# An attention stage with other PSUM banks, another engine that empties the projections, and another order of work in each unit

### Which function is being tuned?

```python
# layer 0, attention; 16 heads, NOPE = 32, ROPE = 64, V_HEAD = 32
q = concat(q_nope, rope(q_rope))                       # 96 wide, from nq = rms(x @ w_cq)
k1 = concat(k_nope, rope(x @ w_krope) / N_HEAD)        # latent keys; v1 from ckv
ks, vs = keys and values of the 64 kept tokens         # top_k(x @ w_imp)
kw, vw = keys and values of the window branch          # rope on kw
a1 = attn(q, k1, v1, causal=True)
a2 = attn(q, ks, vs, causal=False)
a3 = attn(q, kw, vw, causal=True)
out = g[:, 0] * a1 + g[:, 1] * a2 + g[:, 2] * a3       # g = softmax gate of each batch element
return concat_heads(out) @ w_proj
# x = x + attention(moe(x)); then an LSTM, a quantised linear layer, a second recurrent layer,
# a gated scan, a styled product and a mixture of 8 experts
```

### What was edited?

ScalarE alone empties a projection bank into SBUF, and VectorE rotates from that copy. The low f16 part of the rows of maxima is no longer made or used. The selected keys' values share `ps_a`, so `ps_m` has three banks instead of two. The projections and maxima have other units, and in a unit the values come ahead of the projection. The diff, cut to its core; lines that begin with # say where a part stands:

```diff
-    PV_LAG = 3
+    PV_AT = {(w + 3) % UNITS: [((w + 3) // UNITS, w)] for w in range(UNITS)}
-    USES = {0: ("q", 0), 1: ("win", 0), 2: ("max", 1), 3: ("lat", 0), 4: ("pair", 1), 5: ("sel", 0), 6: ("q", 1),
-            7: ("win", 1), 8: ("pair", 0), 9: ("lat", 1), 11: ("max", 0)}
+    USES = {0: ("q", 0), 1: ("max", 1), 2: ("win", 0), 3: ("lat", 0), 4: ("q", 1), 5: ("win", 1), 6: ("lat", 1),
+            7: ("pair", 1), 8: ("sel", 0), 9: ("pair", 0), 10: ("max", 0)}
...
-    COPY_A = {2: (-1, 1), HALF0 + PV_LAG: (0, 0)}
-    COPY_B = 3
+    MBANKS = 3
+    COPY_AT = {2: (-1, 1), 3: (-1, 2), 7: (0, 0)}
+    PV_OF = (HALF0, SEL, UNITS)
+    CLOSING = (("pair", 0), ("pair", 1), ("sel", 0))
...
-    MAX_AT = {5: (0, 3, 1), 6: (3, 5, 1), 7: (5, 7, 1), 8: (7, 9, 1), 10: (9, 13, 1), 11: (13, 17, 1), 12: (17, 21, 1),
-              0: (21, 26, 0)}
+    MAX_AT = {3: (0, 1), 5: (1, 4), 6: (4, 7), 7: (7, 10), 8: (10, 13), 9: (13, 16), 10: (16, 19), 11: (19, 22),
+              12: (22, 25), 0: (25, 26)}
...
-        ps_m = [ps(f"ps_m{j}") for j in range(2)]
-        ps_a, ps_b, ps_q = ps("ps_a"), ps("ps_b"), ps("ps_q")
+        ps_m = [ps(f"ps_m{j}") for j in range(MBANKS)]
+        ps_a, ps_q = ps("ps_a"), ps("ps_q")
...
# GpSimd
-                        pool.tensor_tensor(src[0:ROPE, :], src[0:ROPE, :], rot[j % 2][:], ALU.add).then_inc(pool_step, 1)
+                        wait_alone(pool, roped, head * NR + ROPES.index(use) + 1, passed)
+                        pool.tensor_tensor(src[0:ROPE, :], straight[j % 2][:], rot[j % 2][:], ALU.add).then_inc(pool_step, 1)
...
# ScalarE: the three copies of a head's values now all read ps_a
-                        act.mul(raw[j % 2][ROPE:QK, :], ps_q[ROPE:QK, :], QK_SCALE).then_inc(act_read, 1)
+                        rows = slice(ROPE if kind == "lat" else 0, QK)
+                        act.mul(raw[j % 2][rows, :], ps_q[rows, :], QK_SCALE).then_inc(act_read, 1)
...
# VectorE: the three passes over ps_q and the one that wrote qT_lo[MROW] are gone; after the unit's maxima:
+                def rotate(i, hd, u, use):
...
+                    wait_alone(v, act_read, head * NA + act_uses_before(u) + 1, passed)
+                    v.tensor_tensor(turn[a], x[z, :], sin[z], ALU.mult)
+                    v.tensor_tensor(turn[z], x[a, :], sin[a], ALU.mult)
+                    v.tensor_tensor(straight[j % 2][:], x[0:ROPE, :], cos, ALU.mult).then_inc(roped, 1)
...
# TensorE, use_bank
-                        wait_alone(pe, act_read, period * NA + act_uses_before(u), passed)
-                        wait_alone(pe, dve_read, period * ND + dve_uses_before(u), passed)
+                        last = sorted(USES)[use_index(u) - 1]
+                        if USES[last] in BY_ACT or isinstance(i, int):
+                            wait_alone(pe, act_read, period * NA + act_uses_before(u), passed)
+                        if USES[last] in CLOSING or isinstance(i, int):
+                            wait_alone(pe, turned, period * NF + closings_before(u), passed)
...
# TensorE, scores
-                        rows = QK if x else QKM
+                        rows = QK if x + y else QKM
...
# TensorE, row_maxima
-                        wait_alone(pe, max_read, head * NM + j - 1, passed)
-                    bank = ps_m[j % 2]
+                        wait_alone(pe, max_read, head * NM + j - (1 if j < NM % MBANKS else MBANKS - 1), passed)
+                    bank = ps_m[j % MBANKS]
...
# TensorE, times_values: the selected keys' values go to ps_a
-                                mm = pe.matmul(ps_b[(2 * h + j) * VH:(2 * h + j + 1) * VH, :], values, probs[h][0:KEEP, :],
+                                mm = pe.matmul(ps_a[(2 * h + j) * VH:(2 * h + j + 1) * VH, :], values, probs[h][0:KEEP, :],
...
# TensorE, unit: after the scores
+                    for later, w in PV_AT.get(u, ()):
+                        if there(i, hd, -later):
+                            times_values(i, hd, -later, w)
                     if u in USES:
                         use_bank(i, hd, u)
-                    if len(maxes) > 2:
-                        row_maxima(i, hd, u, maxes[2])
-                    ahead, w = (0, u - PV_LAG) if u >= PV_LAG else (-1, u - PV_LAG + UNITS)
-                    if there(i, hd, ahead):
-                        times_values(i, hd, ahead, w)
-                    for j in maxes[3:]:
+                    for j in maxes[2:]:
                         row_maxima(i, hd, u, j)
```

More of the change, by code:

```diff
@@ L740, in before_on @@
         return (0, max(x for x in same if x < c)) if c > same[0] else (-1, same[-1])
-    PV_LAG = 3
+    PV_AT = {(w + 3) % UNITS: [((w + 3) // UNITS, w)] for w in range(UNITS)}
     OWN_AT = 8
-    USES = {0: ("q", 0), 1: ("win", 0), 2: ("max", 1), 3: ("lat", 0), 4: ("pair", 1), 5: ("sel", 0), 6: ("q", 1),
-            7: ("win", 1), 8: ("pair", 0), 9: ("lat", 1), 11: ("max", 0)}
+    USES = {0: ("q", 0), 1: ("max", 1), 2: ("win", 0), 3: ("lat", 0), 4: ("q", 1), 5: ("win", 1), 6: ("lat", 1),
+            7: ("pair", 1), 8: ("sel", 0), 9: ("pair", 0), 10: ("max", 0)}
+    AT = {use: u for u, use in USES.items()}
     AHEAD = {("max", 1): 0, ("pair", 1): -1, ("sel", 0): -1, ("pair", 0): 0}
@@ L750, in attention_heads @@
     BY_ACT = [use for use in USES.values() if use[0] in ("q", "win", "lat", "max")]
-    BY_DVE = [use for use in USES.values() if use[0] != "lat"]
-    NP, NU, NA, ND = len(PIECES), len(USES), len(BY_ACT), len(BY_DVE)
-    COPY_A = {2: (-1, 1), HALF0 + PV_LAG: (0, 0)}
-    COPY_B = 3
+    ROPES = [use for use in PIECES if use[0] != "lat"]
+    NP, NU, NR, NF = len(PIECES), len(USES), len(ROPES), 3
+    NA = len(BY_ACT)
+    MBANKS = 3
+    COPY_AT = {2: (-1, 1), 3: (-1, 2), 7: (0, 0)}
+    PV_OF = (HALF0, SEL, UNITS)
+    CLOSING = (("pair", 0), ("pair", 1), ("sel", 0))
     MAXES = [(0, 2, 0)] + [(qi, kind, 0) for kind in range(2) for qi in range(4)]
@@ L783, in attention_heads @@
         rot = [sb(f"rot{j}", [ROPE, BANK]) for j in range(2)]
+        straight = [sb(f"straight{j}", [ROPE, BANK]) for j in range(2)]
         prob = [sb(f"prob{j}", [P, BANK]) for j in range(SLOTS)]
@@ L786, in attention_heads @@
         top = [sb(f"row_max{j}", [P, TQ, 3, 2]) for j in range(2)]
-        sA, sB = sb("pair_rows", [P, BANK]), sb("sel_rows", [P, BANK])
+        closed = [sb(f"closed{j}", [P, BANK]) for j in range(NF)]
         mixes = sb("mixes", [P, 2, 4, 2])
@@ L790, in attention_heads @@
         part = sb("o_part", [P, 4, 2, VH])
-        masked = [sb(f"masked{j}", [P, BANK]) for j in range(2)]
+        masked = [sb(f"masked{j}", [P, BANK]) for j in range(MBANKS)]
         ps_s = [ps(f"ps_s{j}") for j in range(BANKS)]
-        ps_m = [ps(f"ps_m{j}") for j in range(2)]
-        ps_a, ps_b, ps_q = ps("ps_a"), ps("ps_b"), ps("ps_q")
+        ps_m = [ps(f"ps_m{j}") for j in range(MBANKS)]
+        ps_a, ps_q = ps("ps_a"), ps("ps_q")
         def s_(name):
@@ L801, in attention_heads @@
         lat_hi, lat_rope, ready = s_("lat_hi"), s_("lat_rope"), s_("ready")
-        use_mm, act_read, dve_read = s_("use_mm"), s_("act_read"), s_("dve_read")
+        use_mm, act_read, turned = s_("use_mm"), s_("act_read"), s_("turned")
         made, pool_step = s_("made"), s_("pool_step")
@@ L806, in attention_heads @@
         own_ready = s_("own_ready")
-        a_copied, b_copied, fin_step = s_("a_copied"), s_("b_copied"), s_("fin_step")
+        a_copied, fin_step, roped = s_("a_copied"), s_("fin_step"), s_("roped")
         dve = s_("dve")
@@ L826, in over_heads @@
                     unit(NH // 2 - 1, hd, u)
-            for u in range(6):
+            for u in range(AT["sel", 0] + 1):
                 unit(NH // 2 - 1, 2, u)
@@ L834, in act_uses_before, with closings_before, maxima @@
             return sum(1 for w, use in USES.items() if w < u and use in BY_ACT)
-        def dve_uses_before(u):
-            return sum(1 for w, use in USES.items() if w < u and use in BY_DVE)
+        def closings_before(u):
+            return sum(1 for w, use in USES.items() if w < u and use in CLOSING)
+        def maxima(i, hd, u):
+            return list(range(*MAX_AT[u])) if u in MAX_AT and there(i, hd, 1 if u else 0) else []
         def head_of(i, hd, ahead):
@@ L858, in _ @@
                         sp.dma_start(kT[par][kind][0][MROW, :], k.max_rows[kind, :, 0:T]).then_inc(ind_in, 16)
-                last_piece = use_index(9) + 1
+                last_piece = use_index(AT["lat", 1]) + 1
                 with sp.Fori(0, NH // 2 - 1) as i:
@@ L891, in unit @@
                     src = raw[j % 2]
-                    wait_alone(pool, act_read, head * NA + act_uses_before(u) + 1, passed)
-                    if kind != "lat":
-                        wait_alone(pool, dve_read, head * ND + dve_uses_before(u) + 1, passed)
-                        pool.tensor_tensor(src[0:ROPE, :], src[0:ROPE, :], rot[j % 2][:], ALU.add).then_inc(pool_step, 1)
+                    if kind == "lat":
```

(74 more changed lines are left out.)

### What does the profiler show before the change?

One profiled execution on the slowest core, in us unless ns is written; L12 is line 12 of the kernel. 1 busy time (PEld: TensorE's weight loads), 2 busy tenths in 40 slices (PEclk: granted clock), 3 DMA queues, 4 the chain that ended last, 5 costly groups with the idle time before them and its releaser, 6 DMA issues. The chain is left out here.

```text
span 4901.8 us, 189947 instructions
## 1 busy us (share of the span) xinstructions
PE 4311.6 (88%) x75384; PEld 2987.7 (61%) x75384; DVE 3130.3 (64%) x17296; ACT 1903.9 (39%) x6735; POOL 638.4 (13%) x715
## 2 busy tenths in 40 slices
PE   8965889898879898876999999999999999997668
PEld 5622333333323333335889889888989888987346
DVE  5645555555245555544888788878878878886341
ACT  4411333333323334342444444444444444443121
POOL 0000333333033333323000000000000000000002
PEclk9986899999989999995555555555555555555769
DMA  2100000000000000010000000000000000000024
GB/s 70 35 28 7 4 4 4 3 4 2 21 3 5 2 3 2 2 46 2 4 4 4 5 4 4 4 5 4 4 5 4 4 5 4 4 4 3 14 93 114
DMA packets 52909, 66.91 MB, mean 14 GB/s; under 512 B 22185, under 2 KB 44721, under 8 KB 52110
## 3 DMA queue, kind: packets, MB, share of 16 engines
q1 hardware_dynamic: 47706, 51.51, 3.3%
q0 software_dynamic: 3072, 4.26, 0.5%
q10 hardware_dynamic: 1332, 0.02, 0.0%
HBM read 49.42 MB, written 6.36 MB: 11 GB/s over the span
## 5 line engine op out<-in xcount | busy, mean ns | idle before, releaser
L938 ACT ACTIVATE prob<-ps_s 128x512 f32<-128x512 f32 (+4 forms) x832 | 408.0, 499 | 635.7 <-PE ps_s L1154 617.8
L1616 PEld LDWEIGHTS ps_lstm<-hp,wh 128*128 128x128 f16 x12276 | 414.7, 106 | 265.1 <-DVE hp L1855 237.7
L1616 PE MATMUL ps_lstm<-hp,wh 128*128 128x2 f16 x12276 | 491.5, 167 | 92.2 <-DVE hp L1855 29.8
L1616 PE MATMUL ps_sru<-hp,wr 128*128 128x2 f16 x12276 | 469.6, 165 | 32.6 <-DVE hp L1876 32.6
L1710 ACT ACTIVATE gates<-pre 128x12 f32<-128x12 f32 x1024 | 219.2, 214 | 717.7 <-DVE pre L1754 717.7
L1622 PE MATMUL ps_sru<-hp,wr 128*128 128x4 f16 x12276 | 470.0, 166 | 3.9 <-DVE hp L1827 3.9
L1622 PE MATMUL ps_lstm<-hp,wh 128*128 128x4 f16 x12276 | 469.9, 166 | 0.0
L1616 PEld LDWEIGHTS ps_sru<-hp,wr 128*128 128x128 f16 x12276 | 406.5, 104 | 36.4 <-DVE hp L1876 36.4
L1622 PEld LDWEIGHTS ps_sru<-hp,wr 128*128 128x128 f16 x12276 | 406.5, 104 | 4.4 <-DVE hp L1827 4.4
L1622 PEld LDWEIGHTS ps_lstm<-hp,wh 128*128 128x128 f16 x12276 | 406.5, 104 | 0.0
L895 POOL TENSOR_TENSOR raw<-raw,rot 64x512 f32<-64x512 f32 x128 | 161.4, 1261 | 1466.2 <-DVE rot L1036 1455.5
(11 more groups left out here) (450 smaller groups left out, 10469.0 us busy)
## 6 DMA issues: line engine op xcount, KB each, us to landing
ex_w<-in_fc_dram SPq DMA_DIRECT2D x16, 1024.0 KB
moe_w<-in_ew_dram SPq DMA_DIRECT2D x8, 1024.0 KB, 6.0
wk<-in_w_wink_dram SPq DMA_DIRECT2D x32, 96.0 KB, 2.0
rows_scratch<-rows SPq DMA_DIRECT2D x1, 2112.0 KB, 7.8
xT<-in_xT_dram SPq DMA_DIRECT2D x2, 1024.0 KB, 9.1
moe_w<-in_sw_dram SPq DMA_DIRECT2D x2, 1024.0 KB, 9.4
x_res<-in_xT_dram SPq DMA_DIRECT2D x2, 1024.0 KB, 6.4
out_dram<-base_rows SPq DMA_DIRECT2D x1, 2048.0 KB, 7.5
```

Source lines behind the costliest of these rows:

```text
L938: act.activation(prob[SLOT_OF[c]][0:rows, 0:n], ps_s[BANK_OF[c]][0:rows, 0:n], ACT.Exp, scale=SCALE / QK_SCALE ** 2).then_inc(exp_done, 1)
L1616: pe.matmul(ps[:, s, 1, place[c], :], w2[:, q, c * P:(c + 1) * P], hp[:, q, 0, :], start=False, stop=False, skip_group_check=True)
```

### How fast was the old version?

| | |
|---|---|
| median of 3 runs | 4897.45 us (4892.45 to 4909.82) |
| the profiled execution, own time | 4903.55 us |
| its span in the profile | 4901.8 us |
| TensorE busy over the span | 4311.6 us, 88% |
| VectorE, ScalarE, GpSimd busy | 64%, 39%, 13% |

### What was expected?

TensorE was taken to bound the heads, so only its idle time could be won: 4897 - 119 (waits gone) + 6 (new waits for ScalarE) - 4 = 4780 us, predicted between 4740 and 4845 us.

### Did it help?

New time over old: 0.9766, so faster.

| | median us | range | runs |
|---|---|---|---|
| before | 4897.01 | 4892.45 to 4909.82 | 4 |
| after | 4780.47 | 4777.52 to 4799.06 | 4 |

The ratio is 0.9766, 95% interval 0.9735 to 0.9797: 2.3% faster, 117 us, against 4780 us predicted. The profiled execution took 4778.66 us, its span 4776.9 us.

What follows compares the result with a forecast made beforehand.

Steps and rivals of the forecast that it cites:

- TensorE bounds the heads, and no matmul goes away: Between 500 and 2160 us TensorE is the bound, busy 623.72 of 700 us in a steady stretch; the change removes no matmul.
- only idle time can be won: In the heads only TensorE's idle time can be gained: 76.3 of 700 us, about 180 us over both batch elements.
- 85% of the 139.5 us of waits for maxima and for the projection bank will go: TensorE's waits for row maxima (66.3 + 16.8 us) and the projection bank (38.7 + 17.7 us) shrink by 119 us.
- Three maxima per unit rather than four or five help: Maxima spread at three per unit help, with a third bank, to shrink TensorE's waits for maxima greatly; no separate size.
- The rotation stays as long on VectorE: VectorE's rotation keeps its length but reads an SBUF copy; before, three passes of about 0.68 us each read the bank.
- New waits for ScalarE's copies of the values cost 6 us: ScalarE empties the one values bank three times per head just before refilling: 32 heads x 0.2 us, 6 us.
- Keys are made early enough for the maxima: Keys are made earlier than the row maxima need them, by several microseconds.
- ScalarE held up by key buffers, at 4961 us: ScalarE waits for projections and GpSimd-held key buffers; late exponentials cost TensorE 6 us per head, saving 4; slower 0.03.

### Why the time was predicted right, for reasons that were partly wrong

The main cause of the 2.3% is the third bank of row maxima. Put alone into the kernel before, it made it 145 us faster (4753.98 us, ratio 0.9705, interval 0.9680 to 0.9730), more than the whole change (ratio 0.9766). Taken alone out of the changed kernel, it cost 184 us (4973.34 us).

- *TensorE bounds the heads, and no matmul goes away*: right. But *only idle time can be won* was too narrow. Per head idle fell from 5.2 to 2.7 us, and busy time from 42.4 to 41.4 us with as many matmuls. The granted clock counts as well: see below.
- *85% of the 139.5 us of waits for maxima and for the projection bank will go*: 68% did (to 42.3 us for maxima, under 2 us for the projection bank). What failed is to price both waits by their microseconds in the trace. The third bank alone took 76 us of waits for maxima away (83.1 to 7.6) and gave 145 us. ScalarE's emptying alone took the 56.4 us for the rotation away and gave nothing (4901.28 us against 4900.94). Over 30 us came back as waits for maxima and for the rescaling of finished values, both VectorE's work, and more heads ran at a lower clock (below). In the changed kernel it was worth something: with VectorE emptying again, and rotating ahead of a unit's third maximum, it was 38 us slower (4828.02 us). Whether the third bank or the new schedule makes that difference was not run.
- *Three maxima per unit rather than four or five help*: not in the time. With the old units and three banks the kernel took 4777.84 us, the same within the intervals.
- *The rotation stays as long on VectorE*: no. Its passes went from 0.68 us to 0.78 to 0.93 us on average.
- *New waits for ScalarE's copies of the values cost 6 us*: mis-sized. The trace shows 49.8 us, and the order of the unit is what makes them. With the projection ahead of the values again 6.4 us are left, and the kernel took 4727.43 us (ratio 0.9632, interval 0.9601 to 0.9664), 66 us less than with the change as it is. The forecast gave the order no price beyond those 6 us.
- *Keys are made early enough for the maxima*: about right. TensorE waited 9.6 us for GpSimd's keys and queries over all heads.
- *ScalarE held up by key buffers, at 4961 us*: hardly. ScalarE did wait for GpSimd about once per head, 48.1 us in all, but TensorE never waited for a score bank in the heads. With the projection first ScalarE waited 53.0 us for GpSimd, and the kernel took 4727 us.

So 4780 us was met by luck: two errors cancelled. The bank was worth about 60 us more than the waits that named it, and the order in the unit cost 66 us where the forecast had 6.

The forecast had no term for the clock, and it explains part of both surprises. Of 26 full heads in each trace, 14 ran partly at a lower clock (a mean under 0.98) in the kernel before, 2 with the third bank alone and 24 with ScalarE's emptying alone. Such a head took some 1.3 to 3.6 us longer than one at full clock. With the bank alone a head at full clock has 3.3 us less idle time and 1.0 us less modelled busy time, where the waits for maxima that went were 2.4 us per head; the fewer heads at a lower clock come on top. With the emptying alone a head at full clock was 0.5 us shorter (47.1 against 47.6), and ten more heads at a lower clock lost it again. Left open: what the earlier keys and the dropped low row of maxima are worth, how much the slower rotation passes cost, and what part of the 1.0 us of busy time is real.

### What carries over to other kernels?

When a bounding engine writes results in turn to a few banks, and a slower engine reads them, try one more bank first: here it gave more alone than the whole change did. Removing another wait before that can only move it to the reader. Price a wait by an experiment, not by its row: here 76 us of waits were worth 145, and 56 us worth nothing. Compare the granted clock of the stretch, too: it can differ between two kernels that do the same work. When two accumulations are merged into one bank to free another, put other work of the engine between the end of the first and the start of the second, as long as the copy takes.

### What did the runs show of the hardware?

Moving the rotation's operand from PSUM to SBUF made VectorE and GpSimd hold each other up. In the kernel after (start, length):

```profile
1606.88 1.15 POOL L910 TENSOR_TENSOR k_lat_lo<-raw,k_lat_hi 32x512 f16<-32x512 f32 x1 [0.18 <-POOL k_lat_hi L908]
1607.05 1.52 DVE L1036 TENSOR_TENSOR rot<-raw,sin 32x512 f32<-32x512 f32 x1 [4.50 <-ACT raw L962]
1608.58 0.68 DVE L1037 TENSOR_TENSOR rot<-raw,sin 32x512 f32<-32x512 f32 x1
```

The VectorE pass begins inside a GpSimd pass that ends at 1608.03 us and takes 1.52 us; the next, with the same shape, takes 0.68. Over the whole run (minimum, median and maximum ns):

```profile
L1036 DVE TENSOR_TENSOR rot<-raw,sin x128: 678/698/1581, 482.2 to 1972.1; 32x512 f32<-32x512 f32 x128
```

With VectorE reading the projection from PSUM again, all passes of the same shape took 679 to 684 ns. GpSimd is held up more rarely: its longest cast of 96x512 query values took 978 ns (median 608), and 612 ns with VectorE reading from PSUM. The Trainium skill, "SBUF — State Buffer", section "SBUF: two separate sides", says that a VectorE instruction with two SBUF inputs and a GpSimd instruction that reads SBUF exclude each other for a whole instruction. The trace agrees in the main: the VectorE pass ended 0.54 us after GpSimd's, so it had stood still for most of its 1.52 us, though a pass that starts only then would have needed the full 0.68 us.

TensorE's granted clock fell as single long waits ended. With ScalarE's emptying alone, TensorE waited 2.41 us for a bank of maxima until 1740.74 us, and from 1741 us on its granted clock was 0.50, the lower level of 1.2 GHz, until about 1744 us. In the kernel before it waited 1.91 us until 1937.59 us, and from 1938 to 1940 us the clock was 0.50. These are two places; that the wait is the cause of the fall is suggested by the counts of heads above (14, 2 and 24 of 26) and not shown by a run of its own.
